# A two-layer graph attention kernel: unread products in TensorE's pauses, and the order of masks, copies and folds in four places

**Profile.** How to read it: one execution, slowest core, us unless ns; L and a number is a source line. 1 busy time by engine, 2 the same in 40 slices (tenths; PEclk the granted TensorE clock), 3 DMA queues, 4 the chain that set the end, 5 groups by cost and what they waited for, 6 DMA issues and landing times.

```text
span 1486.7 us, 36462 instructions
## 1 busy us (share of the span) xinstructions
PE 1441.2 (97%) x12888; PEld 1268.1 (85%) x12888; DVE 1224.6 (82%) x2794; ACT 919.0 (62%) x836; POOL 279.2 (19%) x391
## 2 busy tenths in 40 slices
PE   7688999999999999999999999999999999999998
PEld 7566888888888888888888888888788888888887
DVE  4999898888888888988888889877777777777775
ACT  5998888888888888988888889863011000010000
POOL 0002222322223221222222223211111011000010
PEclk9889999999999999999999999999999999999999
DMA  9279999999999999999999999961211111111110
GB/s 325 99 249 361 343 348 358 332 349 338 339 340 327 363 328 336 345 344 343 335 350 329 354 318 361 325 150 57 62 55 56 60 53 55 55 57 55 53 55 23
DMA packets 173339, 348.93 MB, mean 235 GB/s; under 512 B 78464, under 2 KB 124160, under 8 KB 140544
## 3 DMA queue, kind: packets, MB, share of 16 engines
q1 hardware_dynamic: 172736, 348.24, 71.0%
q10 hardware_dynamic: 576, 0.33, 0.1%
HBM read 302.38 MB, written 29.36 MB: 223 GB/s over the span
## 4 chain that ended last, share of the span: by engine, by line
PE 90%; DVE 2%; ACT 2%; DMA 1%; issue 1%; POOL 0%; SPq 0%; ACTq 0%; DVEq 0%; POOLq 0%
PE psum L1251 57%; PE psum L1340 30%; PE psum L1303 1%; DMA adj_in<-in_adj 1%; PE psum L1266 1%; ACT present L489 1%; ACT edges L497 1%; PE psum L1260 0%; DVE masks L853 0%; ACT s_row L479 0%; ACT wts_neg L279 0%; DVE edges L773 0%; DVE scratch L269 0%; DVE edges L764 0%; ACT masks L529 0%
## 5 line engine op out<-in xcount | busy, mean ns | idle before, releaser
L1251 PE MATMUL psum<-wts_neg,masks 128*128 128x258 f16 x3968 | 882.4, 274 | 0.5 <-DVE masks L853 0.5
L1251 PE MATMUL psum<-wts_pos,masks 128*128 128x258 f16 x3968 | 882.3, 273 | 0.0
L489 ACT ACTIVATE present<-adj_in,sig_bias 128x2048 fp8e3<-128x2048 int32 x256 | 504.1, 1992 | 3.1 <-DMA adj_in<-in_adj 1.5
L1251 PEld LDWEIGHTS psum<-wts_neg,masks 128*128 128x128 fp8e4 x3968 | 385.9, 97 | 52.1 <-issue 0.6
L1251 PEld LDWEIGHTS psum<-wts_pos,masks 128*128 128x128 fp8e4 x3968 | 386.6, 97 | 50.1
L1340 PE MATMUL psum<-s_row,masks 128*128 128x258 f16 x3584 | 411.1, 273 | 2.9 <-DVE masks L853 2.9
L1340 PEld LDWEIGHTS psum<-s_row,masks 128*128 128x128 fp8e4 x3584 | 349.3, 97 | 54.5 <-issue 3.4
L853 DVE TENSOR_SCALAR masks<-words 128x1024 uint16<-128x1024 uint16 x768 | 269.3, 420 | 67.1 <-DMA words<-codes 36.5
L497 ACT ACTIVATE edges<-s_row,neg_thr 128x2048 int8<-128x2048 f32 x128 | 255.2, 1995 | 60.5 <-DVE codes L778 60.1
L690 ACT ACTIVATE acc<-psum,scale_first 128x258 f32<-128x258 f32 x64 | 30.5, 476 | 401.5 <-PE psum L1340 372.7
L1167 POOL TENSOR_TENSOR veps<-mv,eps 128x1 f32<-128x1 f32 x128 | 136.5, 1066 | 518.9 <-DVE mv L910 518.8
(11 more groups left out here) (148 smaller groups left out, 908.1 us busy)
## 6 DMA issues: line engine op xcount, KB each, us to landing
adj_in<-in_adj SPq DMA_DIRECT2D x256, 1024.0 KB, 6.8
words_dram<-words SPq DMA_DIRECT2D x64, 256.0 KB, 6.1
present<-words_dram SPq DMA_DIRECT2D x64, 256.0 KB, 2.4
xh_dram<-scratch SPq DMA_DIRECT2D x64, 128.0 KB, 6.0
wts_pos<-in_x SPq DMA_DIRECT2D x16, 256.0 KB, 8.9
x_res<-in_x SPq DMA_DIRECT2D x64, 64.0 KB, 5.7
x_res<-xh_dram SPq DMA_DIRECT2D x64, 64.0 KB, 1.7
out<-scratch SPq DMA_DIRECT2D x64, 64.0 KB, 1.6
```

Of the source, the lines that this page charges most:

```text
L489: nc.scalar.activation(present[:, q, :].bitcast(FLAG), adj_in[:, q, :], ACT.Sigmoid, bias=sig_bias[:, 0:1], scale=64.0, saturate=False).th ...
L1251: last = nc.tensor.matmul(acc_ps[b][kind][:, 0:COLS], stationary(masks[:, b, kind], j), wts[:, j, :], start=(n == 0), stop=(n == TILES - 1))
```

**Timings so far.**

- median of 3 runs: 1488.65 us (1487.53 to 1491.26)
- profiled execution: 1488.49 us, span 1486.7 us
- TensorE busy: 1441.2 us, 97%
- VectorE busy: 1224.6 us, 82%
- ScalarE busy: 919.0 us, 62%
- GpSimd busy: 279.2 us, 19%
- share of TensorE in the chain that ended last: 90%

**Task.**

```python
def gat(x, A, W, b, a, ba):          # N = 8192 nodes, D = 128 features, f32
    h = x @ W + b                    # layer 0 uses W.T
    e = (h @ a[:D])[:, None] + (h @ a[D:])[None, :] + ba
    # layer 0 alone: e = where(e > 0, e, 0.2 * e)
    return softmax(where(A > 0, e, -big), axis=1) @ h

x = layernorm(x + gat(x, adj, ...))  # layer 0, leaky scores
x = layernorm(x + gat(x, adj, ...))  # layer 1, plain sum of scores
```

**Patch.** Eight edits. (1) TensorE runs f32 128x128 products of `ones` into a bank that nobody reads: 64 before it waits for tile 0's masks, 40 before share (0, 3), 24 before it waits for tile 1's masks. (2) Share (1, 6) is taken behind share (0, 6). (3) VectorE makes tile 2's masks before the branch and the low edges of tile 3, and the constant of the scores later. (4) ScalarE copies the transposed tile first in iterations 3 and 4; in tile 4 TensorE transposes at block 44 and multiplies at 62. (5) SyncE issues the first store of features ahead of the transpose of words. (6) In layer 1 ScalarE copies only the first bank; VectorE's fold reads the other from PSUM. (7) In layer 1 the masks of tile 4 are made ahead of the folds. (8) GpSimd adds the bias last in its loop.

```diff
--- before.py
+++ after.py
@@ -207,7 +207,7 @@
         acc1_ps = [(bank[0], bank[1]), (bank[2], bank[3]), (bank[4], bank[5])]
 
         xT_ps, s2_ps, mean_ps = (bank[0], bank[1], bank[6]), (bank[6], bank[7], bank[0], bank[1]), bank[5]
-        warm_ps = bank[5]
+        warm_ps, busy_ps = bank[5], bank[4]
 
         def h_ps(b):
             return psum[:, 2 + 2 * b:4 + 2 * b, 0:2 * (D + 2)].rearrange("p n (k c) -> p n k c", c=D + 2)
@@ -250,7 +250,8 @@
         shifted, scale_made = sem("shifted"), sem("scale_made")
         squared, squares_summed, k1_in, k1_out = sem("squared"), sem("squares_summed"), sem("k1_in"), sem("k1_out")
         words_landed = [sem("words_landed0"), sem("words_landed1")]
-        any_made, masks1_made, acc1_done, acc1_copied = sem("any_made"), sem("masks1_made"), sem("acc1_done"), sem("acc1_copied")
+        any_made, masks1_made = sem("any_made"), sem("masks1_made")
+        first_done, acc1_done, first_copied = sem("first_done"), sem("acc1_done"), sem("first_copied")
         x1_landed = [sem("x1_landed0"), sem("x1_landed1")]
         fold1, stats1, veps1, rstd1, out_made = sem("fold1"), sem("stats1"), sem("veps1"), sem("rstd1"), sem("out_made")
         out_stored = [sem("out_stored0"), sem("out_stored1")]
@@ -372,10 +373,10 @@
                 if fed:
                     feed(0, n + 4, u)
                     feed(1, n + 4, u)
+                if n == 3:
+                    store_xh(0)
                 if turned and n > 2:
                     turn_words(n + 2, u)
-                if n == 3:
-                    store_xh(0)
                 if fed:
                     feed(2, n + 4, u)
                     feed(3, n + 4, u)
@@ -618,16 +619,14 @@
 
             def iteration(n, u=0, last=False):
                 copy_acc(n - 1, u)
-                if n >= 5:
+                if n >= 3:
                     copy_x1T(n - 2, u)
                 if not last:
                     make_present(0, n + 3, u)
                     make_present(1, n + 3, u)
-                    if n in (2, 4):
-                        copy_x1T(n - 2)
+                    if n == 2:
+                        copy_x1T(0)
                     make_signs(2, n + 3, u)
-                    if n == 3:
-                        copy_x1T(1)
                     make_present(2, n + 3, u)
                     make_signs(3, n + 3, u)
                     make_present(3, n + 3, u)
@@ -679,22 +678,21 @@
             act.wait_ge(y1_dve, len(y1_on_dve) + 1)
             high_half(wts_neg, slots1[0], FIRST, 1.0 / LO).then_inc(hi1, 1)
 
-            def copy_acc1(n, u=0):
+            def scale_first_bank(n, u=0):
                 t, b = 2 * u + n, n % 2
-                act.wait_ge(acc1_done, t + 1)
+                act.wait_ge(first_done, t + 1)
                 if n == 0:
                     act.wait_ge(scale_made, 1)
                 if n >= 2:
                     act.wait_ge(fold1, STEPS1 * (t - 2) + 1)
-                first, rest = acc1_ps[2 if n == 2 else b]
-                nc.scalar.mul(acc[:, b, 0:COLS], first[:, 0:COLS], scale_first[:, 0:1])
-                nc.scalar.copy(acc[:, b, COLS:2 * COLS], rest[:, 0:COLS]).then_inc(acc1_copied, 1)
+                nc.scalar.mul(acc[:, b, 0:COLS], acc1_ps[2 if n == 2 else b][0][:, 0:COLS],
+                              scale_first[:, 0:1]).then_inc(first_copied, 1)
 
             for t in range(4):
-                copy_acc1(t)
+                scale_first_bank(t)
             with act.Fori(0, (TILES - 4) // 2) as u:
                 for k in range(2):
-                    copy_acc1(k + 4, u)
+                    scale_first_bank(k + 4, u)
 
         @block.vector
         def _(dve):
@@ -782,8 +780,6 @@
                 take_h(c)
                 if c >= 1:
                     largest_h(c - 1)
-                if c == 10:
-                    score_constant()
             largest_h(CHUNKS - 1)
 
             steps = [0]
@@ -798,6 +794,7 @@
             nc.vector.tensor_reduce(cst[:, 0:1], s12[:, :, 1], AX.X, ALU.max)
             dve.wait_ge(hmax_in, CHUNKS)
             nc.vector.tensor_reduce(cst[:, 1:2], chunk_max[:, :], AX.X, ALU.max).then_inc(hmax_in, 1)
+            score_constant()
             dve.wait_ge(score_consts, 3)
             thresholds(0, TILES)
             dve.wait_ge(hmax_out, 1)
@@ -882,7 +879,7 @@
             dve.wait_ge(exp_out, 1)
             scaled_v((0, 1))
 
-            def fold_tile(done, t, b, descale, copied, landed, nth, stats):
+            def fold_tile(done, t, b, descale, copied, rest, landed, nth, stats):
 
                 n = [0]
                 count = STEPS0
@@ -893,7 +890,11 @@
                     dve.wait_ge(done, count * t + n[0])
 
                 dve.wait_ge(copied, t + 1)
-                chained(nc.vector.tensor_tensor(total[:, :], acc[:, b, 0:COLS], acc[:, b, COLS:2 * COLS], ALU.add))
+                if rest is None:
+                    rest = acc[:, b, COLS:2 * COLS]
+                else:
+                    dve.wait_ge(acc1_done, t + 1)
+                chained(nc.vector.tensor_tensor(total[:, :], acc[:, b, 0:COLS], rest, ALU.add))
                 src = total[:, :]
                 chained(nc.vector.scalar_tensor_tensor(num[:, :], src[:, HALF:COLS], 1.0 / LO, src[:, 0:HALF],
                                                        ALU.mult, ALU.add))
@@ -997,14 +998,15 @@
             make_codes(2)
             low_neg(7)
             low_pos(7)
-            make_branch(3)
-            make_edges_low(3)
             dve.wait_ge(later_in, 16 * LATER)
             dve.wait_ge(lo_pos, NG)
             nc.vector.tensor_tensor(squares, w1_sb[:, :], w1_sb[:, :], ALU.mult).then_inc(squared, 1)
             dve.wait_ge(hsum_done, 1)
             nc.vector.memset(mean_row[:, D:HALF], 1.0)
             step(nc.vector.tensor_scalar(mean_row[:, 0:D], mean_ps[:, 0:D], cst[:, 8:9], None, ALU.mult))
+            make_masks(2)
+            make_branch(3)
+            make_edges_low(3)
 
             def bound_features():
                 dve.wait_ge(squares_summed, 1)
@@ -1058,15 +1060,15 @@
                 nc.vector.scalar_tensor_tensor(flat, words_in[:, b, :], 1, words_in[:, b, :],
                                                ALU.logical_shift_right, ALU.bitwise_or).then_inc(any_made, 1)
 
-            def unpack1(t, b, older=False):
+            def unpack1(t, b, older=None):
                 dve.wait_ge(any_made, t + 1)
-                if older:
-                    dve.wait_ge(acc1_done, t - 1)
+                if older is not None:
+                    dve.wait_ge(acc1_done, older)
                 unpack(words[:, b], mask1(t, b), 0).then_inc(masks1_made, 1)
 
             def iteration(n, u=0, masked=True, coded=True, branched=True, beside=(), after=()):
                 t = 2 * u + n
-                if masked:
+                if masked and n > 1:
                     make_masks(n + 1, u)
                 if n == 2:
                     bound_features()
@@ -1075,7 +1077,7 @@
                 if coded:
                     make_edges_high(n + 2, u)
                     make_codes(n + 2, u)
-                fold_tile(fold, t - 1, 1 - n % 2, cst[:, 5:6], acc_copied, x_biased, t, stats_made)
+                fold_tile(fold, t - 1, 1 - n % 2, cst[:, 5:6], acc_copied, None, x_biased, t, stats_made)
                 for job in after:
                     job()
                 if branched:
@@ -1120,7 +1122,7 @@
             finish_h1(TILES - 2)
             low1(5)
             low1(6)
-            fold_tile(fold, TILES - 1, 1, cst[:, 5:6], acc_copied, x_biased, TILES, stats_made)
+            fold_tile(fold, TILES - 1, 1, cst[:, 5:6], acc_copied, None, x_biased, TILES, stats_made)
             join_words1(2, 0, 32)
             normalise(TILES - 1, 1, rstd_made, x1_made, xh_stored[1], 16 * (JH - 1))
             unpack1(2, 0)
@@ -1139,24 +1141,30 @@
             dve.wait_ge(hsum_done, 2)
             nc.vector.tensor_scalar(mean_row[:, 0:D], h1_ps[:, 0:D], k1[:, 3:4], None, ALU.mult)
 
-            def iteration1(t, b, nth, nth_w, last=False, older=True):
-                if not last and (not isinstance(t, int) or t > 2):
+            def iteration1(t, b, nth, nth_w=None, older=True):
+                if nth_w is not None:
                     join_words1(t + 1, 1 - b, nth_w)
-                    unpack1(t + 1, 1 - b, older=True)
-                fold_tile(fold1, t - 1, 1 - b, k1[:, 0:1], acc1_copied, x1_landed[1 - b], 16 * nth, stats1)
+                    unpack1(t + 1, 1 - b, older=t)
+                rest = acc1_ps[2 if isinstance(t, int) and t == 3 else 1 - b][1][:, 0:COLS]
+                fold_tile(fold1, t - 1, 1 - b, k1[:, 0:1], first_copied, rest, x1_landed[1 - b], 16 * nth, stats1)
                 normalise(t - 1, 1 - b, rstd1, out_made, out_stored[1 - b], 16 * (nth - 1) if older else None)
+
 
             join_words1(3, 1, 32)
             unpack1(3, 1)
+            join_words1(4, 0, 48)
```

(43 more changed lines are left out.)

**Outcome.** About level: a run takes 0.27% more time than it did.

The changed kernel takes 1492.81 us (median of 10 executions, 1490.96 to 1495.15), the kernel before 1488.9 us in the same comparison. The ratio is 1.0027, with a 95% interval of 1.0017 to 1.0036: a small but real loss, just outside the range of 1478.5 to 1491.5 and against the forecast of a small gain.

The account below looks back on a forecast made before the run. The prediction took TensorE to bound the kernel, with only its pauses to win back: 1488.65 + 0 (opening) - 2.9 (second layer) - 0.65 (tail) = about 1485 us, forecast 1485.0, range 1478.5 to 1491.5.

Parts of the forecast that it names:

- a neutral opening: Opening, up to tile 4: 7.7 us saved against about 8 us of later masks, so a net change near zero.
- 2.9 us saved in the second layer: Second layer: tile 4's masks are made before the folds, so TensorE's 2.9 us wait goes.
- 0.65 in the tail: Tail: first bank scaled under the last group, VectorE reads the other from PSUM; the copies leave the end, 0.65 us.
- the lengths of the inserts: Opening, weight stage: unread products last 14.5, 9.0 and 5.4 us, overshooting pauses of 9.6, 4.0 and 2.2 us.
- a shift by 9 us: Opening, VectorE: tile 3's branch and edges stand behind tile 0's last share; codes near 125, all that follows 9 us later.
- 7.7 us saved: Opening, tile 3: copying the transposed tile ahead of the loads removes a 6.0 us wait and 1.7 us of half clock.
- 8 us of later masks: Opening: cost of VectorE's later masks and codes, about 8 us, set against the earlier copy's saving.
- a TensorE run dry once more in tiles 4 to 6: Rival, tiles 4 to 6: later masks and ScalarE's blocking behind copies cost 8 us, giving 1494; chance of slower 0.10.

**Why the prediction was wrong.**

The prediction was 1485 us: a neutral opening, 2.9 us saved in the second layer, 0.65 in the tail. The measured time is 1492.8. The second layer and the tail came as forecast; the opening lost what they saved, and more.

**The main cause: the unread products last nearly twice as long as the pauses, and VectorE's program then waits for TensorE.** An f32 128x128 product is two instructions on TensorE, 0.113 us each (128 of them took 14.53 us). The three inserts took 14.5, 9.1 and 5.5 us, in pauses of 9.6, 4.0 and 2.2 us in the kernel before. With everything else of the change kept and the products left out, the kernel took 1482.6 us instead of 1492.8; with half as many, which fit their pauses, 1482.5; and put alone into the kernel before, they made it 5.0 us slower (1494.0 against 1489.0). The prediction had this step and the lengths of the inserts right. The Trainium skill, FP8 and Floating Point Precision, section TensorE Precision Notes, says that true FP32 takes four passes through the array. Four passes of 128 columns at 2.4 GHz would be 0.213 us, an estimate from that page; the trace shows two instructions of 0.113 us, 0.226 in all, and so agrees.

**The second part: tile 2's masks ahead of tile 3's branch make VectorE idle.** These masks overwrite tile 0's, so they wait for the last of the eight shares in which tile 0 is multiplied. With the inserts that share ended at 116.0 us, VectorE idled 4.2 and 6.3 us among the masks, and the 3.5 us of tile 3's branch and edges stood behind. Put back ahead of the masks with the inserts kept, they brought the time from 1492.8 to 1487.6 us. With the inserts gone VectorE idled only 1.0 us there, and the same step gave 1.4 us (1482.6 to 1481.3), which the intervals do not tell from zero. Seen from the other side, leaving the products out gave 10.2 us with the new order and 6.3 with the old one (1487.6 to 1481.3). The two parts of the change harm each other: the order costs mainly what TensorE's delay leaves VectorE to wait for. The prediction had this too, as a shift by 9 us, which it then counted as about 8. In this profile the codes of tile 3 came 7.6 us later; with the copies put back and nothing else changed, 4.8 us later (120.0 against 115.2), where the first product started at 58.0 and not at 60.7 us; from that start to the codes it is 62.1 us in both.

**The step that failed: "7.7 us saved" by the earlier copy of the transposed tile.** The kernel before waited 6.0 us in tile 3 for that copy, with 1.7 us of half clock behind it, and the prediction booked both as won once the wait was gone. The wait did go (0.9 us left). But a wait of 6.9 us appeared in tile 5, before the transpose of tile 3's normalised rows. With the copies and blocks put back in their old places and all else kept, the 6.2 us wait stood in tile 3 again, the one in tile 5 was 0.9 us, and the time was 1491.2 us, if anything 1.7 us better. So this edit won nothing here: TensorE's wait was moved, not removed.

What sets that wait is the stretch of VectorE's program from the codes of tile 3 to the normalised rows of tile 3, which tile 5 transposes. Read from eight timelines, in us ("store" is the wait for a store of features within the stretch):

| kernel | codes of tile 3 | normalised rows of tile 3 | between | of it store | from the rows to the end |
|---|---|---|---|---|---|
| before | 115.2 | 166.3 | 51.1 | 3.0 | 1320.4 |
| changed | 122.8 | 174.2 | 51.4 | 3.8 | 1319.2 |
| changed, no products | 112.3 | 162.2 | 49.8 | 2.2 | 1319.1 |
| changed, half the products | 111.0 | 161.6 | 50.6 | 3.0 | 1319.3 |
| before with the products | 119.3 | 171.2 | 51.9 | 3.9 | 1322.0 |
| changed, tile 3's branch first | 116.7 | 166.7 | 50.0 | 2.4 | 1319.0 |
| changed, no products, branch first | 111.8 | 161.9 | 50.1 | 2.5 | 1318.6 |
| changed, copies back | 120.0 | 170.3 | 50.2 | 2.6 | 1318.4 |

Without the wait for the store the stretch is 48.1 us in the two kernels with the old program and 47.6 in all six with the new one, and the last column moves by 0.9 us among those six. So the end follows the codes of tile 3 and that store, whatever TensorE waits for in tile 3. In the kernel before, the stretch already ended close behind TensorE, as one of its waits says, the one before tile 5's transpose:

```profile
PE psum L1260 <- DVE scratch L916: 0.7, 1, 0.7
```

A TensorE that came 7.7 us earlier would wait 7.7 us longer there, unless the rows come earlier too. The prediction set 7.7 us saved against 8 us of later masks, as if both acted on TensorE's start of tile 4. The later codes moved the normalised rows of tile 3 by their full 7.6 us (7.9 with the store), and the saving acted on nothing. So the opening was not near zero: in the profiles it lost the 7.9 us and 2.2 more of half clock behind the new wait.

The store is a part that neither the prediction nor the experiments separate. VectorE normalises tile 2 into a buffer that must first be stored. The change issues this store earlier in SyncE's program, 27.9 us behind the codes of tile 3 instead of 32.0, but from there to VectorE's going on it took 10.5 us instead of 5.9, and VectorE's wait became 3.8 us instead of 3.0. No run has this edit alone.

**What the prediction did not see.** The constant of the scores was moved behind VectorE's loop over the chunks of x. In the kernel before VectorE waited 4.75 us there for the transfer of the bias:

```profile
29.80 0.29 DVE L730 TENSOR_TENSOR guarded<-x_res 128x128 f32<-128x128 f32 x1 [4.75 <-DMA ba_sb<-in_ba]
```

After, that wait is gone and tile 1's masks start at 82.65 instead of 86.11 us: 3.5 us earlier. It can account for the codes that come 2.9 us earlier in the kernel without products, and it means that the loss would probably have been larger without it. It was not run alone, so neither is shown.

**What was right.** In the second layer the wait before tile 4 went from 2.9 to 0.3 us. In the tail VectorE's fold starts 1.16 us after the last group's start instead of 1.95, so 0.8 us are saved where 0.65 was forecast. From tile 5's feature product to the end the kernel is 3.5 us shorter, as forecast (3.55). From the normalised rows of tile 3 to the end it is only 1.2 us shorter, since the new wait in tile 5 left TensorE near the half clock: 36 matmuls took 6.17 us instead of 3.96. As a rival the prediction named a TensorE run dry once more in tiles 4 to 6 with the half clock behind it, at 1494 us. A wait in tile 5 with the half clock behind it is what happened, though for VectorE's rows and not for ScalarE's copy, and this rival deserved much more than its tenth.

The Trainium skill, TensorE: Matmul & The Clock Gate, Part 1, describes the clock as throttled by default and released by activity. The trace agrees: the granted clock was 0.53 behind the wait in tile 5 and 1.00 from 180 us on. What such a clock is worth here is another matter: half the products kept the shares at full clock, and the time did not change (1482.5 against 1482.6 us).

**What to carry to other kernels.**

Removing TensorE's wait pays only up to the next chain: before booking it, follow each later input of TensorE back and ask when it would be ready if TensorE came earlier. A short wait that already stands there, 0.7 us here, says that the next chain is as close as that. An idle stretch filled with unread work needs the work's measured length, here two instructions for each f32 product. What runs past the pause is paid for when another engine waits for what stands behind it: 13 us too many cost 5.0 us alone, and 10.2 us together with the new order of the masks. Put work that waits for another engine's last step behind work that is ready, and judge two such edits together, since each can make the other costly.

**What the runs showed of the hardware.**

The clock recovered by unread products was worth nothing measurable, though it shortened a share's first matmuls from 0.40 to 0.28 us each: in these profiles the end followed VectorE's codes and a store, not TensorE. The same code reached its first unread product at 60.7 us in one profiled run and at 58.0 to 58.1 in three others. These 2.7 us are more than half of the 3.9 us of loss that this study had to explain; comparing profiles needs such a milestone, and the medians decide. The first store of features held VectorE until 10.5 us after its issue in the changed kernel and until 5.9 us after it in the kernel before: issued 4 us earlier behind the same codes, it did not land earlier. Why it took longer is open.
